# Subtracting the row tops inside the score product, by rows of q's stack

## The diff under test

The stacks get eight new first rows. In k's stack they hold, once for all, which head of a quad is meant (`pick`, laid by one DMA); in q's stack they are zero while scores by query are made, and then hold the negated tops of the quad in two parts, written there straight from PSUM. A score by key is then one matmul for each key tile. The rest, in short:

- `neg_out` writes 8 rows of 512 columns (two heads at a time) twice for each quad, in place of one tile of 128 rows by 256; the halves are shared out between ScalarE (0.0, 0.1, 1.0) and VectorE (1.1, 2.0, 2.1).
- The pads' maxima and sums are scattered by one pair of matmuls and copied out once.
- x plus the projection's bias is written by VectorE into PSUM (`add_x`); GpSimd's sum and TensorE's matmuls of it with the identity go.
- `v_bias_projected` and `proj_bias_out` come later, `fc2_start` ahead of the second norm's transposes; the counts of blank matmuls change.

```diff
-R_MASK = PARTS * WS + 3
+R_MASK = TOPS + PARTS * WS + 3
...
-FILL_FIRST, FILL_START, FILL_PADS, FILL_STACK, FILL_QUERY, FILL_NORM, FILL_SPLIT = 5, 2, 1, 6, 1, 8, 1
+FILL_FIRST, FILL_START, FILL_PADS, FILL_NORM, FILL_SPLIT = 5, 2, 3, 8, 1
+FILL_STACK, FILL_KEYS, FILL_MLP = (5, 2), 1, 5
...
+            def clear_tops():
+                sp.dma_start(q_stack[0:TOPS, :, :].bitcast(F32), const_rows[0:TOPS, :].unsqueeze(1)
+                             .broadcast_to([TOPS, HEADS, TOK])).then_inc(s_no_tops, 16)
...
+            def stack_pick_rows():
+                act.wait_ge(s_misc, 16)
+                act.activation(pick[:, :, :], sel_in.unsqueeze(2).broadcast_to([TOPS, QUAD, TOK]), ACT.Copy).then_inc(s_picked, 1)
+                act.wait_ge(s_picked, 1)
+                act.wait_ge(s_krows, 2)
+                act.dma_start(k_stack[0:TOPS, :, :].bitcast(F32).rearrange("p (g i) t -> p g (i t)", i=QUAD),
...
-            def neg_out(l, g):
+            def neg_out(l, g, half):
                 dve.wait_ge(s_tt, QUADS * l + g + 1)
-                dve.tensor_scalar(neg_t[g][:, :], tops_t[g], -1.0, None, ALU.mult).then_inc(s_negt, 1)
+                dve.wait_ge(s_negt[g], 2 * l + half)
+                dve.tensor_scalar(stacked_tops(g, half), tops_t[g].unsqueeze(1).broadcast_to([TOPS, 2, TOK]), -1.0, None,
+                                  ALU.mult).then_inc(s_negt[g], 1)
...
+            def add_x(l):
+                dve.wait_ge(s_rmax, PAIRS * (l + 1))
+                dve.wait_ge(s_pb, l + 1)
+                dve.wait_ge(s_xc, l)
+                dve.tensor_tensor(both_summed, (x0, x1)[l][:, :, :], proj_bias[:, :].unsqueeze(1).broadcast_to([P, TILES, D]),
+                                  ALU.add).then_inc(s_xpb, 1)
...
                 tops(l, 2)
+                neg_out(l, 1, 1)
                 pad_arguments(l)
-                neg_out(l, 2)
+                neg_out(l, 2, 0)
+                neg_out(l, 2, 1)
                 pad_sums(l)
+                add_x(l)
...
+                if h % 2 == 0:
+                    pe.wait_ge(s_negt[g], 2 * l + h % QUAD // 2 + 1)
                 for c, (at, count) in enumerate(((0, NEAR), (NEAR, TOK))):
-                    dst = key_banks[h][:, at:at + count]
-                    pe.matmul(dst, k_stack[0:P, h, c * P:(c + 1) * P], q_stack[0:P, h, 0:count], start=True, stop=False)
-                    if h % QUAD == 0 and c == 0:
-                        pe.wait_ge(s_negt, QUADS * l + g + 1)
-                        pe.wait_ge(s_sel, 1)
-                    last = pe.matmul(dst, sel[:, h % QUAD:h % QUAD + 1].broadcast_to([P, P]), neg_t[g][:, 0:count],
-                                     start=False, stop=True)
+                    last = pe.matmul(key_banks[h][:, at:at + count], k_stack[0:P, h, c * P:(c + 1) * P], q_stack[0:P, h, 0:count],
+                                     start=True, stop=True)
...
                 pads_transposes(l, 0)
-                v_bias_projected(l)
 
                 pe.wait_ge(s_klo, GROUPS * (l + 1))
                 fill(FILL_PADS, H)
                 pads_transposes(l, 1)
-                fill(FILL_STACK, H)
+                v_bias_projected(l)
+                fill(FILL_STACK[l], H)
                 by_query(l, 0)
                 by_query(l, 1)
-                scatter(l, 0)
-                fill(FILL_QUERY, H)
                 by_query(l, 2)
-                scatter(l, 1)
+                scatter(l)
...
                 by_key(l, 2)
+                fill(FILL_KEYS, H)
+                by_key(l, 3)
                 top_transposes(l, 1)
-                by_key(l, 3)
+                fill(FILL_KEYS, H)
                 by_key(l, 4)
+                fill(FILL_KEYS, H)
                 by_key(l, 5)
+                fill(FILL_KEYS, H)
+                top_transposes(l, 2)
                 by_key(l, 6)
-                top_transposes(l, 2)
+                fill(FILL_KEYS, H)
                 by_key(l, 7)
...
-                projection_start(l)
                 projection(l, 0)
                 projection(l, 1)
                 projection(l, 2)
-                fill(FILL_NORM, H)
+                fill(FILL_MLP, H)
+                fc2_start(l)
                 norm_transposes(1, l)
-                fc2_start(l)
```

More of the change, by code:

```diff
@@ L49 @@
 PARTS = 7
-R_MASK = PARTS * WS + 3
+TOPS = 2 * QUAD
+R_MASK = TOPS + PARTS * WS + 3
 R_REST = 96
-R_WINDOW = PARTS * HD
-TOP_LO = 64
+R_WINDOW = TOPS + PARTS * HD
 def rows_of(part, count):
-    return slice(part, part + PARTS * (count - 1) + 1, PARTS)
+    return slice(TOPS + part, TOPS + part + PARTS * (count - 1) + 1, PARTS)
 C_FC1, C_QB, C_KB, C_VB = 0, MC, MC + GROUPS, MC + 2 * GROUPS
@@ L100, in build @@
         pad_mask = misc[0:PADT, M_PADS:M_SEL].rearrange("p (s h) -> p s h", h=HEADS)
-        onehot, sel_in = misc[0:SPREAD, M_ONEHOT:M_PADS], misc[0:P, M_SEL:M_FOLD]
+        onehot, sel_in = misc[0:SPREAD, M_ONEHOT:M_PADS], misc[0:TOPS, M_SEL:M_FOLD]
         fold, quarter = misc[:, M_FOLD:M_QUARTER], misc[:, M_QUARTER:MISC]
         const_rows = misc[:, M_ROWS:M_ONEHOT]
-        sel = sb("sel", [P, QUAD], F32R)
+        pick = sb("pick", [TOPS, QUAD, TOK], F32R)
         minus_half = sb("minus_half", [P, TILES])
@@ L122, in build @@
         x1 = sb("x1", [P, TILES, D])
-        proj_bias, x_pb = sb("proj_bias", [P, D]), sb("x_pb", [P, TILES, D])
+        proj_bias = sb("proj_bias", [P, D])
         result = sb("result", [P, TILES, D])
@@ L144, in build @@
         pad_top0 = sb("pad_top0", [PADT, HEADS])
-        pack_max, pack_sum = sb("pack_max", [64, HEADS]), sb("pack_sum", [64, HEADS])
+        pack = sb("pack", [64, 2, HEADS])
+        pack_max, pack_sum = pack[:, 0, :], pack[:, 1, :]
         pad_t = sb("pad_t", [P, 2, TILES, HEADS])
@@ L151, in build @@
         row_max, top = sb("row_max", [P, HEADS, TILES]), sb("top", [P, TILES, HEADS])
-        neg_top = [sb(f"neg_top{g}", [P, TILES, P]) for g in range(QUADS)]
-        neg_t = [sb(f"neg_t{g}", [P, TOK], F32R) for g in range(QUADS)]
+        neg_top = [sb(f"neg_top{g}", [P, TILES, TOPS]) for g in range(QUADS)]
         probs = [sb(f"probs{h}", [P, NEAR + TOK]) for h in range(HEADS)]
@@ L168, in build @@
         q_banks, k_banks, rel_banks, v_bank = (E, F), (G, H), (C, DD), A
-        pad_banks, scatter_banks = (B, E), (F, H)
-        pair_scores, key_banks, tops_banks, av_banks = (AB, CD), (E, F, E, F, A, E, F, A, E, F, A, E), (G, G, C), (H, G, F)
-        bias_bank, fold_bank, summed = G, B, (C, DD)
+        pad_banks, scatter_bank = (B, E), F
+        pair_scores, key_banks, tops_banks, av_banks = (AB, CD), (E, F, E, F, A, E, F, A, E, F, A, E), (G, G, B), (H, G, F)
+        bias_bank, fold_bank, summed = G, B, (C[:, TOK:], DD[:, TOK:])
+        both_summed = CD[:, :].rearrange("p (t c) -> p t c", t=TILES)[:, :, TOK:TOK + D]
         norm1_spread = [bank[:, 0:D] for bank in (C, DD)]
@@ L174, in build @@
         pads = [bank[0:PADT, 0:2 * GR].rearrange("p (x k h) -> p x k h", x=GROUPS, h=GH) for bank in pad_banks]
-        pads_qb = scatter_banks[0][0:PADT, 0:HEADS]
-        scattered = [bank[:, TOK:TOK + TILES * HEADS].rearrange("p (a h) -> p a h", h=HEADS) for bank in scatter_banks]
-        tops_t = [bank[0:P, 0:TOK] for bank in tops_banks]
+        pads_qb = scatter_bank[0:PADT, 0:HEADS]
+        scattered = scatter_bank[:, TOK:TOK + 2 * TILES * HEADS].rearrange("p (a j h) -> p a j h", j=2, h=HEADS)
+        tops_t = [bank[0:TOPS, 0:TOK] for bank in tops_banks]
         pad_fold = fold_bank[:, 0:QUADS * BLOCKS].rearrange("p (g b) -> p g b", b=BLOCKS)
@@ L186, in build @@
         s_qkv = [[sem(f"{n}_weights_loaded{l}") for n in "qkv"] for l in range(LAYERS)]
-        s_rest = sem("stack_rest_zeroed")
-        s_blank, s_half, s_set, s_neg0, s_sel = (sem(n) for n in (
-            "blank_set", "minus_half_set", "constants_set", "neg_top_zeroed", "sel_rounded"))
+        s_rest, s_no_tops, s_pick = sem("stack_rest_zeroed"), sem("stack_tops_zeroed"), sem("k_pick_rows_stacked")
+        s_picked = sem("pick_rows_set")
+        s_blank, s_half, s_set = (sem(n) for n in ("blank_set", "minus_half_set", "constants_set"))
         s_relw, s_whi, s_qwlo, s_vwlo, s_whi1, s_wlo1, s_w1hi, s_w1lo = (sem(n) for n in (
@@ L208, in build @@
             "max_combined", "masked", "top0", "top", "below_top", "exp2", "sums_combined", "weighed", "total", "scattered"))
-        s_s, s_rmax, s_top, s_tt, s_negt = (sem(n) for n in ("scores_by_query", "row_max", "top", "top_transposed", "neg_t"))
+        s_s, s_rmax, s_top, s_tt = (sem(n) for n in ("scores_by_query", "row_max", "top", "top_transposed"))
+        s_negt = [sem(f"neg_tops_stacked{g}") for g in range(QUADS)]
         s_parts = [sem(f"top_parts{g}") for g in range(QUADS)]
@@ L217, in build, with stacked_tops @@
         s_res, s_out = sems("result_copied"), sem("out_stored")
+        def stacked_tops(g, half):
+            h = g * QUAD + 2 * half
+            return q_stack[0:TOPS, h:h + 2, :]
```

(71 more changed lines are left out.)

5 lines of the change are left out of this document (removed).

## What the kernel has to compute

```python
q, k, v = qkv(layer_norm(x))                # x padded to 28 x 28, cut in windows of 14 x 14
attn = (q * scale) @ k.T
attn = attn + rel_h[:, :, :, :, None] + rel_w[:, :, :, None, :]
attn = softmax(attn)                        # padded tokens take part as keys
x = shortcut + (attn @ v) @ proj_w + proj_b
x = x + gelu(layer_norm(x) @ fc1_w + fc1_b) @ fc2_w + fc2_b
```

## The kernel as it stood

| what | before |
|---|---|
| median of 3 runs | 108.52 us (106.86 to 109.11) |
| the profiled execution, its own time | 105.45 us |
| its span on the slowest core (core 5) | 103.7 us |
| TensorE busy | 95.5 us (92%) |
| VectorE busy | 60.6 us (58%) |
| ScalarE busy | 43.1 us (42%) |
| GpSimd busy | 29.2 us (28%) |
| VectorE `w_lo` subtractions, x4 between 28 and 54 us, mean | 1,097 ns |
| ScalarE exponential of a head, 128x480, mean | 571 ns |

### One profiled run, no edit

The page is one execution under the profiler, slowest core; times in us unless marked ns, Lnnn a source line. Parts: engine busy times, 40 slices in busy tenths (PEclk is TensorE's granted clock), DMA queues, the critical chain, the costliest instruction groups (busy, mean ns, idle before and its releaser), DMA issues.

```text
span 103.7 us, 1911 instructions; the slowest of 8 cores (101.9 to 103.7 us)
## 1 busy us (share of the span) xinstructions
PE 95.5 (92%) x705; PEld 75.3 (73%) x705; DVE 60.6 (58%) x159; ACT 43.1 (42%) x94; POOL 29.2 (28%) x62
## 2 busy tenths in 40 slices
PE   6797999989999999989997899989999999989990
PEld 2446999747798758569982799837698667749980
DVE  2444352569994798679636652548995477662010
ACT  0719461431279554026452282431249546023411
POOL 7459952235160000279302012227110000020000
PEclk9999999999999999999999999999999999999999
DMA  1970479538998996000000029940000000000002
GB/s 48 213 194 14 126 216 265 159 95 252 252 183 211 124 391 232 6 0 0 6 0 3 0 77 281 238 131 0 0 0 0 0 6 0 0 3 0 0 0 76
DMA packets 6785, 9.86 MB, mean 95 GB/s; under 512 B 934, under 2 KB 4439, under 8 KB 6776
## 3 DMA queue, kind: packets, MB, share of 16 engines
q1 hardware_dynamic: 6342, 9.51, 33.9%
q10 hardware_dynamic: 434, 0.24, 1.1%
HBM read 5.76 MB, written 0.20 MB: 57 GB/s over the span
## 4 chain that ended last, share of the span: by engine, by line
issue 32%; PE 31%; DVE 12%; POOL 9%; DMA 9%; ACT 2%; SPq 2%; POOLq 1%; DVEq 0%
PE bank_cd L864 9%; DVE row_max L693 8%; DMA qkv_in<-in_qkv_w 5%; PE bank_cd L1010 4%; PE bank_g L795 4%; DMA q_stack<-rel_lo 3%; PE bank_ab L795 3%; PE bank_e L795 3%; POOL w_hi L342 3%; PE bank_h L795 2%; PE bank_f L795 2%; POOL rel_heads L317 2%; PE bank_h L801 2%; DVE xn L624 2%; PE bank_ab L906 1%
## 5 line engine op out<-in xcount | busy, mean ns | idle before, releaser
L801 PE MATMUL bank_h<-blank 128*128 128x512 bf16 x49 | 14.6, 421 | 1.0 <-DVE blank L745 1.0
L303 POOL TENSOR_TENSOR norm_rstd<-norm_var,minus_half 128x2 f32<-128x2 f32 x4 | 2.8, 700 | 31.9 <-DVE norm_var L611 31.9
L801 PEld LDWEIGHTS bank_h<-blank 128*128 128x128 bf16 x49 | 5.0, 104 | 5.8 <-issue 1.4
L1010 PE MATMUL bank_cd<-w,hid 128*128 128x192 f32 x48 | 8.8, 326 | 0.0
L528 ACT ACTIVATE probs<-bank_e 128x480 f32<-128x480 f32 x10 | 5.7, 571 | 6.7 <-PE bank_e L939 6.7
L464 ACT ACTIVATE xn_hi<-bank_ab 128x256 fp32r<-128x256 f32 x8 | 2.8, 381 | 13.0 <-PE bank_ab L809 13.0
L1010 PEld LDWEIGHTS bank_cd<-w,hid 128*128 128x128 f32 x48 | 7.7, 190 | 0.0
L693 DVE TENSOR_REDUCE row_max<-bank_ab 128x4 f32<-128x1024 f32 x6 | 7.3, 1220 | 0.6 <-PE bank_ab L906 0.6
L693 DVE TENSOR_REDUCE row_max<-bank_cd 128x4 f32<-128x1024 f32 x6 | 7.3, 1212 | 0.0
L658 DVE TENSOR_TENSOR rel_lo<-bank_cd,rel_hi 84x512 fp32r<-84x512 f32 x4 | 2.7, 686 | 6.7 <-ACT rel_hi L493 6.7
L935 PE MATMUL bank_e<-q_stack,k_stack 128*128 128x224 f32 (+1 forms) x20 | 5.5, 297 | 0.0
(11 more groups left out here) (208 smaller groups left out, 253.3 us busy)
## 6 DMA issues: line engine op xcount, KB each, us to landing
w_in<-in_fc_w SPq DMA_DIRECT2D x2, 768.0 KB, 8.4
qkv_in<-in_qkv_w SPq DMA_DIRECT2D x6, 192.0 KB, 7.0
w<-in_fc_w SPq DMA_DIRECT2D x2, 576.0 KB, 10.0
q_stack<-q_hi SPq DMA_DIRECT2D x4, 192.0 KB, 2.8
k_stack<-k_hi SPq DMA_DIRECT2D x4, 192.0 KB, 3.3
q_stack<-rel_hi SPq DMA_DIRECT2D x4, 168.0 KB
q_stack<-rel_lo SPq DMA_DIRECT2D x4, 168.0 KB
wp<-in_proj_w SPq DMA_DIRECT2D x2, 288.0 KB, 5.9
```

Source lines behind the costliest of these rows:

```text
L303: pool.tensor_tensor(norm_rstd[i][:, :], norm_var[i][:, :], minus_half[:, :], ALU.pow).then_inc(n_rstd[i], 1)
L801: pe.matmul(bank[:, :], blank[:, :], blank[:, 0:1].broadcast_to([P, 512]), start=True, stop=True)
L1010: last = pe.matmul(summed[a][:, 0:D], hid[:, m, a * P:(a + 1) * P], w2[l][:, m, :], start=False, stop=(m == MC - 1), skip_group_check=True)
```

## Forecast, written ahead of the run

Three engines (TensorE, ScalarE, VectorE) were taken to share the limit around the scores by key. The terms, -1.2 + 0.8 + 0.4 - 0.57 - 0.6 = -1.2 us, gave 107.3 us, range 105.6 to 108.9.

## Timing with the edit

The edit cost 4.8% of the run time.

The changed kernel is slower: 111.74 us in the median of its 6 runs (110.88 to 114.14) beside 108.34 us for the kernel before (106.86 to 109.11, 6 runs). The ratio is 1.048, with a 95% interval of 1.036 to 1.060. In some runs of either kernel the cores of one die (cores 0 to 3 or 4 to 7) show a lower clock and take longer; every ratio here leaves such runs out, three of the changed kernel's six, and is therefore not the ratio of the medians (1.031).

What follows compares the result with a forecast made beforehand.

Steps and rivals of the forecast that it cites:

- The bias of fc2: Between the second norm's transposes and fc1: its four matmuls move into a wait, saving 0.3 us a layer.
- The second layer from the first tops to the second norm: Scores by key: two of four matmuls go, gaining about 1.4 us in heads 6 to 11; about 1.2 us kept.
- The waits of VectorE for TensorE: Second layer's scores by key: VectorE was said to wait for TensorE 0.93 us and 0.59 us.
- The same stretch of the first layer: First layer's scores by key: VectorE becomes the limit and the layer loses about 0.8 us.
- VectorE's added work: Around the scores by key: three larger writes for one and the sum with x, some 1.9 us in all.
- The two subtractions in its gaps: First layer's scores by key: two VectorE subtractions of 1.1 us each already stand in the gaps.
- The single scatter: Ahead of the first tops: they are held until the pads' sums are out, costing about 0.2 us a layer.
- The wait ahead of the pads' sum: First layer: the pads' transposes come earlier, which takes away a wait of 0.57 us.
- The way to end slower: Doubled writes into q's stack on the path in both layers, VectorE's added 1.9 us nowhere absorbed: about 109.7 us.

## Looking back

### Why the prediction was wrong

It said 107.3 us (105.6 to 108.9), 1.1% faster; the kernel took 111.74 us, a ratio of 1.048 to the kernel before (1.036 to 1.060). The main cause of the loss is that TensorE's clock fell to its lower level (1.2 GHz) in up to three places, together with new transfers that made the first layer's scores by query start about 2 us late and caused one of these falls. With the clock largely held, by 18 blank matmuls instead of 5 ahead of the first layer's scores by query and by the old entry of the MLP, the changed kernel came to 109.54 us, a ratio of 1.022 (1.012 to 1.031). With the first layer's two new transfers taken away as well (the tops are then not subtracted) and 9 blank matmuls in that place, it came to a ratio of 1.001 (0.993 to 1.009), though VectorE's work was all there. No kernel that makes the whole computation was brought to that time.

- **What failed: a step left out.** The sum had no term for the new transfers and none for the clock. It took the blank matmuls' new counts and the moved bias as if nothing hung on them but the wait they stand in. Of the new transfers, the picking rows, 96 KB sent by ScalarE while the stack's transfers were on their way, delayed the first layer's scores by query by 1.6 to 2.5 us (12.31 and 13.26 us after the first relative product in two traces with it, 10.73 us with this transfer alone left out), the zeros by about 0.4 us, which is less than the cores differ by.
- **The clock at the first scores by query.** Before them TensorE stood still for 1.76 to 3.15 us; on core 7, after 2.86 us, the granted clock of the next 6 us was 0.52. That cost 1.0 us up to the first tops (4.74 us against 3.71 us with 18 blank matmuls instead of 5) and most of the 1.1 us lost from there to the second norm. The Trainium skill, "TensorE: Matmul & The Clock Gate", section "Loop structure matters more than you think", shows a long wait for a DMA ahead of matmuls as the case in which TensorE runs them cold; the trace agrees in the outcome, 0.52 behind a wait for a DMA.
- **The bias of fc2, moved ahead of the second norm's transposes and said to save 0.3 us a layer.** It did where the clock held: 11.1 us for the first MLP on three cores, against 11.39 us before. On the five others the clock fell and it took 12.6 us. With eight blank matmuls and the old order it was back at 11.39 us on all cores. Two things were changed there at once, three blank matmuls fewer and the bias moved; which of them does it was not tried apart.
- **The second layer from the first tops to the second norm, where one matmul for each score was said to gain 1.2 us net.** It gained 0.83 us (16.97 to 16.14 us): the direction was right, the size too large. The waits of VectorE for TensorE that the forecast named went or shrank (the 0.93 us one is gone, the 0.59 us one is 0.36 us). No run takes the removed matmuls and VectorE's new work apart.
- **The same stretch of the first layer, said to lose 0.8 us to VectorE's added work.** Where the clock held it lost 0.13 us (16.97 to 17.10 us) without the new transfers and 0.36 us (17.33 us) with them. VectorE's added work was sized well: its busy time in the stretch grew from 13.6 to 15.3 us (one core of each kernel), by 1.7 us where 1.9 us was said. But the waits it had before took up most of it, so this term was mis-sized. The two subtractions in its gaps took 0.95 and 0.92 us; the 1.1 us put down for each is a mean over four, two of which come later.
- **The single scatter, said to cost 0.2 us a layer.** 0.27 us in the second layer (3.33 to 3.60 us), and 3.60 us in the first where the transfers were gone.
- **The wait ahead of the pads' sum, said to save 0.57 us.** It went and saved nothing. Before, the first tops came 3.34 us after the first score by query in the first layer and 3.33 us in the second, whose chain had no such wait: it hid behind other work. Taking it off as a gain was wrong, and comparing the two layers of the kernel before would have told.
- **The way to end slower** was given as VectorE's doubled writes, 109.7 us. The kernel was slower, but not by that: these writes are all in the kernel that came to 1.001. Nor do the forecast's own terms add up to that price: 2 x 1.9 - 2 x 1.4 + 0.4 - 0.57 - 0.6 = +0.2 us gives about 108.8 us.

Even without the loss of the clock and the transfers, the change's own arithmetic is worth about nothing here: 0.83 us gained in one layer stands against 0.27 us twice, 0.13 us and, in that experiment, the blank matmuls that held the scores by query up by about half a microsecond (11.08 us against 10.50 us). Nor was the clock held everywhere: on three cores of that experiment it still fell in the first layer's scores, and the stretch up to the second norm took 18.07 to 18.25 us instead of 17.10 us.

### What to carry to other kernels

A blank matmul in a wait is not free space: before removing or moving one, look at what TensorE does in the microseconds around it and price the stretch behind it at half the clock. Adding them has a price too: on cores whose data land earlier the blank matmuls themselves hold up the next stage, and the slowest core sets the time. A small transfer (here 0.1 MB of 10) that is sent among transfers on the critical path can cost far more than its bytes suggest, so count its packets and how long each takes; sending a constant one ahead of them is the obvious remedy, which no run here tried. When a wait is to be booked as a gain, check it against a sister stretch (the other layer) that does not have it.

### What the runs showed of the hardware that was not expected

Two transfers of the same 96 KB into eight rows cost differently: 1.6 to 2.5 us and about 0.4 us. They differ in when they were sent (14.8 us, among the stack's; 9.2 us, ahead of them), in the engine that issued them, and in the packets: 32 for the picking rows, 24 of them of 4 KB and 0.56 us in the median, and, by the first queue's 6550 against 6446 with the zeros' first transfer gone, 104 for the zeros. Which of the three makes the difference was not tried apart. The Trainium skill, "DMA: Bandwidth & Descriptors", section "Issuing engines are not separate DMA queues", says that transfers issued by different engines run on the same 16 DMA engines and interleave; the trace agrees, as two of SyncE's issues took 1.69 and 2.25 us after ScalarE's transfer was sent, and 0.80 us later on. The same page, section "Rules for kernel authors", says that an outermost dimension below 16 confines a transfer to at most that many engines; the picking rows' is 8, and the trace agrees as far as it goes: their 32 packets fit 24 pieces of 4 KB and one closing packet on each of 8 engines, and in the changed kernel never more than eight of the 24 were under way at once.

The clock's fall is not the same on all cores: with the same program and the same entry of the MLP five cores fell in the first MLP and three did not (12.6 us and 11.1 us), and in the second four fell and four did not. The five cores with the longest spans (108.3 to 109.6 us) are those that fell in the first; since the slowest core sets the time, a mean over the cores hides what this costs.
